# Self-attention: VectorE takes six more units of each head group into GpSimd's running sums of exponentials

### Which function is being tuned?

```python
B, S, E, H = 2, 2048, 512, 16          # head width 32
qkv = _lin(_ln(x, ln1_g, ln1_b), attn_qkv_w, attn_qkv_b)
q, k, v = jnp.split(qkv, 3, axis=-1)
scores = jnp.einsum('bhqd,bhkd->bhqk', q, k) * 32 ** (-0.5)
scores = jnp.where(jnp.tril(jnp.ones((S, S), bool)), scores, -jnp.inf)
w = jax.nn.softmax(scores, axis=-1)
out = jnp.einsum('bhqk,bhkd->bhqd', w, v)
```

### What does the change do?

Of each head group, VectorE adds one unit of chunk q = 1, two of q = 2 and three of q = 3 to `acc`, in addition to those that GpSimd adds. These six are no longer multiplied with ones on TensorE (48 units in the stage). VectorE makes the two half adds of a unit while it reads the items of the next unit: one after the items of the second head, one after those of the fourth. Each add, on either engine, waits until all earlier adds are done. The plan that spreads the items over the units counts the six as summed units.

```diff
     SUMMED = {1: (1, 1, 0, 0), 2: (2, 2, 1, 0), 3: (2, 2, 2, 1)}
+    BY_VECTOR = {1: (0, 0, 1, 0), 2: (0, 0, 1, 1), 3: (1, 1, 1, 0)}
...
     def summed_of(q):
         off = [k for k in order_of(q) if not is_diagonal(q, k)]
-        return [k for i, k in enumerate(off) if i % q < SUMMED[q][i // q]]
+        return [k for i, k in enumerate(off) if i % q < SUMMED[q][i // q] + BY_VECTOR[q][i // q]]
+
+    def by_vector(q, k):
+        i = [j for j in order_of(q) if not is_diagonal(q, j)].index(k)
+        return i % q >= SUMMED[q][i // q]
...
                     for half in range(2):
                         hs = slice(2 * half, 2 * half + 2)
+                        wait(pool, added, 2 * n + half)
                         if first is not None:
...
                         else:
-                            wait(pool, added, 2 * (n - 1) + half + 1)
                             before = acc[:, slot, hs, :]
...
-                at_unit = {unit_at[w, q, k]: n for n, (w, q, _, k, _) in enumerate(adds)}
+                at_unit = {unit_at[w, q, k]: n for n, (w, q, _, k, _) in enumerate(adds) if not by_vector(q, k)}
...
+                def add_half(n, half):
+                    w, q, _, k, _ = adds[n]
+                    slot, g = sum_number[w, q] % AR, unit_at[w, q, k]
+                    hs = slice(2 * half, 2 * half + 2)
+                    dve.wait_ge(added, 2 * n + half)
+                    dve.wait_ge(exp_done, g * HG + 2 * half + 2)
+                    dve.tensor_tensor(acc[:, slot, hs, :], acc[:, slot, hs, :], pt[:, g % PT, hs, :],
+                                      ALU.add).then_inc(added, 1)
+
+                at_unit = {unit_at[w, q, k] + 1: n for n, (w, q, _, k, _) in enumerate(adds) if by_vector(q, k)}
                 for i in BEFORE:
                     read(i)
                 for g in range(len(UNITS)):
-                    for lot in parts(g):
+                    for h, lot in enumerate(parts(g)):
                         for i in lot:
                             read(i)
+                        if g in at_unit and h % 2:
+                            add_half(at_unit[g], h // 2)
```

### What does the profiler show before the change?

The page is one execution under the profiler, slowest core; times in us unless marked ns, Lnnn a source line. Parts: engine busy times, 40 slices in busy tenths (PEclk is TensorE's granted clock), DMA queues, the critical chain, the costliest instruction groups (busy, mean ns, idle before and its releaser), DMA issues. The chain is left out here.

```text
span 3688.4 us, 56381 instructions
## 1 busy us (share of the span) xinstructions
PE 3547.5 (96%) x21224; PEld 2621.4 (71%) x21224; DVE 1894.8 (51%) x3925; ACT 1448.3 (39%) x2696; POOL 1193.5 (32%) x915
## 2 busy tenths in 40 slices
PE   8998999999999989999999999978999899999999
PEld 7987888888878854544544544447888778888887
DVE  6996333333322257666666666626777633333332
ACT  5776111111222225555555555544656541111111
POOL 3566200000221124545545445455555351000000
PEclk9999999999999979999999999989999999999999
DMA  3444111111245462313312322131222140100000
GB/s 116 137 124 132 58 52 51 50 56 56 64 146 186 179 155 70 90 44 79 90 45 76 90 57 64 27 103 54 71 80 82 58 140 35 35 34 34 34 34 23
DMA packets 227363, 286.67 MB, mean 78 GB/s; under 512 B 26390, under 2 KB 110102, under 8 KB 227120
## 3 DMA queue, kind: packets, MB, share of 16 engines
q1 hardware_dynamic: 222032, 275.52, 24.9%
q10 hardware_dynamic: 5088, 7.87, 0.8%
HBM read 173.49 MB, written 109.31 MB: 77 GB/s over the span
## 5 line engine op out<-in xcount | busy, mean ns | idle before, releaser
L1035 ACT ACTIVATE sa_pt<-sa_sc 128x512 f32<-128x512 f32 (+3 forms) x1280 | 607.6, 537 | 476.9 <-PE sa_sc L1099 471.0
L996 DVE TENSOR_REDUCE sa_part_max<-sa_mp 128x1 f32<-128x512 f32 x768 | 482.2, 682 | 157.3 <-PE sa_mp L1087 156.7
L1087 PE MATMUL sa_mp<-sa_ks,sa_qs 96*128 96x512 f32 (+3 forms) x1280 | 475.7, 391 | 23.0 <-DMA sa_qs<-qk 15.4
L1099 PE MATMUL sa_sc<-sa_qs,sa_ks 97*128 97x512 f32 (+3 forms) x1280 | 490.7, 401 | 7.2 <-ACT sa_pt L1035 5.7
L1099 PEld LDWEIGHTS sa_sc<-sa_qs,sa_ks 97*128 97x128 f32 x1280 | 238.6, 190 | 296.0 <-ACT sa_pt L1035 151.9
L999 DVE CUSTOM_DVE_ANT_0 sa_scrap<-sa_mp,sa_mask_row 128x128 bf16<-128x128 f32 (+3 forms) x512 | 234.9, 486 | 183.9 <-PE sa_mp L1087 180.0
L1087 PEld LDWEIGHTS sa_mp<-sa_ks,sa_qs 96*128 96x128 f32 x1280 | 247.4, 194 | 114.3 <-DVE sa_part_max L996 48.8
L332 ACT ACTIVATE b_ff_act_out<-b_banks,cols 128x512 f32<-128x512 f32 x128 | 88.3, 690 | 577.4 <-PE b_banks L82 577.4
L338 DVE CAST b_ff_h_hi<-b_ff_act_out 128x512 fp32r<-128x512 f32 x128 | 74.6, 583 | 457.7 <-ACT b_ff_act_out L332 457.7
L955 POOL TENSOR_TENSOR sa_acc<-sa_acc,sa_pt 128x1024 f32<-128x1024 f32 x128 | 301.7, 2380 | 20.5 <-ACT sa_pt L1035 19.6
L332 ACT ACTIVATE a_ff_act_out<-a_banks,cols 128x512 f32<-128x512 f32 x128 | 88.3, 690 | 557.9 <-PE a_banks L82 557.9
(11 more groups left out here) (241 smaller groups left out, 7747.2 us busy)
## 6 DMA issues: line engine op xcount, KB each, us to landing
sa_ks<-qk SPq DMA_DIRECT2D x90, 256.0 KB, 4.1
sa_qs<-qk SPq DMA_DIRECT2D x90, 256.0 KB, 4.6
a_ff_raw<-norm_t SPq DMA_DIRECT2D x64, 256.0 KB, 5.1
qk<-a_ff_w_hi SPq DMA_DIRECT2D x12, 1024.0 KB, 4.2
qk<-a_ff_w_lo SPq DMA_DIRECT2D x12, 1024.0 KB, 6.5
a_x_raw<-in_x_t SPq DMA_DIRECT2D x32, 256.0 KB, 3.7
a_res<-in_x SPq DMA_DIRECT2D x32, 256.0 KB, 3.5
y_a<-a_normed SPq DMA_DIRECT2D x32, 256.0 KB, 2.1
```

What stands on the lines that cost most here:

```text
L996: dve.tensor_reduce(found, mp[:, i % MP, 0:width], AX_X, ALU.max).then_inc(item_read, 1)
L1035: act.activation(pt[:, g % PT, h, start:CH], sc[:, (g * HG + h) % SC, start:CH], ACT.Exp, scale=SCALE).then_inc(exp_done, 1)
L1087: pe.matmul(mp[:, i % MP, 0:width], qs[0:STACK, n % QR, h, t * P:t * P + P], ks[0:STACK, u, h, block_ * CH:block_ * CH + width], start=Tru ...
L1099: pe.matmul(sc[:, (g * HG + h) % SC, start:CH], ks[0:STACK + 1, u, h, k * P:k * P + P], qs[0:STACK + 1, n % QR, h, start:CH], start=True, ...
```

### How fast was the old version?

| | |
|---|---|
| time, median of 3 runs | 3688.93 us (3687.18 to 3689.54) |
| the profiled execution: its own time, its span | 3690.18 us, 3688.4 us |
| TensorE (PE) busy | 3547.5 us, 96% of the span |
| VectorE (DVE) busy | 1894.8 us, 51% |
| ScalarE (ACT) busy | 1448.3 us, 39% |
| GpSimd (POOL) busy | 1193.5 us, 32% |
| mean granted TensorE clock | 0.984 |

### What happened to the run time?

New time over old: 1.0034, so close to no change.

The kernel with the change takes 3701.38 us (median of 7 runs, 3696.05 to 3702.66), the kernel before 3688.68 us (7 runs, 3686.86 to 3689.54). The ratio is 1.0034, with a 95% interval of 1.0022 to 1.0045. The forecast was 3671 us, within 3648 to 3696.

The account below looks back on a forecast made before the run. TensorE was taken to set the stage's time. Saving 41 us, less 25 us of idling (3.1 us in each of eight head groups), left 16 us, raised to 18 us for GpSimd catching up: 3671 us, range 3648 to 3696.

Parts of the forecast that it names:

- That TensorE bounds the stage and that the removed work lies on its path: In the stage, TensorE was said to be busy nearly throughout, with the removed multiplications with ones on its path.
- saving of 48 multiplications: On TensorE, each full unit without the multiplication with ones was to save 0.86 us, 41 us for 48 units.
- adds of the three units of q = 1 and q = 2: TensorE idling charged to these VectorE units in each head group: 0.3 us in all.
- adds of the three units of q = 3: TensorE idling charged to these VectorE units in each head group: 0.3, 1.0 and 1.5 us.
- extra gain because pauses let GpSimd catch up: TensorE's pauses were to let GpSimd catch up, raising the expected gain from 16 to 18 us.
- mostly absorbed: A VectorE half add that need not wait for GpSimd was to cost TensorE little, thanks to the item ring.
- The ring of three items: The item buffer between TensorE and VectorE was said to let TensorE run ahead about 2.3 us.
- The length of an add: A VectorE half add of 1024 elements was estimated at 1.15 us, from a 583 ns cast of 512 elements.
- The waits for GpSimd: In chunk q = 3, VectorE was to wait about 1 us at its second such unit and 2 us at its third.
- The way to the other side: Adds of 2 us or more beside GpSimd, or longer waits, make it 3710 us; slower was given chance 0.17.

### Why was the prediction wrong?

**The main cause.** The kernel became slower because VectorE's adds stand in the same queue as the reads that TensorE waits for. Taking the adds out of the changed kernel, and nothing else, brings it from 3701.4 to 3655.2 us: they cost 46.2 us, and the multiplications that they replace had cost 33.4 us. The difference is the 12.7 us of the result. A unit whose exponentials VectorE adds gives it 2.4 us of adds beside some four reads of items (the score tiles from which it takes maxima) of 0.68 us each, 5.1 us in a unit of about 3.4 us. With only three banks of items TensorE then stands still, for 0.60 and 1.01 us at one such place, and its weight loads wait 89.5 us for the item maxima in place of 48.8 us. The last head group shows the same from the other side: in its chunk q = 3 no item is left to read (the last read starts at 2395.5 us, the chunk's first product at 2408.5 us), and there the three units cost 1.0 us together in place of 3.1 us, although VectorE waits 10 to 12 us for the other engines before each of them.

**That TensorE bounds the stage and that the removed work lies on its path: right.** With the multiplications left out and no adds on VectorE, the kernel is 33.4 us faster than before.

**The sum, term by term.** The costs of the adds are read from two middle head groups of the changed kernel that ran at full clock, unit by unit against the kernel without the adds, times 8; the low clock is what is left of the 46.2 us. The last group costs less than the middle ones, 1.9 us in place of 4.4 us, so that the low clock may be up to 14 us.

| term | forecast | measured |
|---|---|---|
| saving of 48 multiplications | 41 us | 33.4 us |
| adds of the three units of q = 1 and q = 2 | 8 x 0.3 = 2.4 us | 8 x 1.2 = 10 us |
| adds of the three units of q = 3 | 8 x (0.3 + 1.0 + 1.5) = 22 us | 8 x (0.1 + 1.5 + 1.6) = 25 us |
| low clock behind the pauses | not in the sum | about 11 us |
| extra gain because pauses let GpSimd catch up | 2 us | none seen |

**The steps that failed.** Three terms carry most of the miss of 30 us: an add alone was said to be "mostly absorbed", the saving was taken too large, and the low clock was put at nothing without a reason. At full clock the change would have ended near 3690 us by this table, within the range of the forecast; the low clock takes it out.

**"An add alone is mostly absorbed": wrong.** The forecast charged 0.3 us in all to the three units of chunks q = 1 and q = 2, where VectorE does not wait for GpSimd. They cost 1.2 us, 0.84 us of it the single unit of q = 1. The ring of three items was taken as 2.3 us of slack. Part of it was already in use before the change, when TensorE's weight loads waited 48.8 us for item reads; how much was free at these units was not measured. With the second half add of each unit cut to 8 columns, the unit of q = 1 cost 0.3 us and the whole kernel took 3674.0 us, so 27.4 of the 46.2 us hang on the second half.

**The size of the saving, forecast as 48 x 0.86 = 41 us: too large.** It was 33.4 us (with the new plan of items in it), 4.3 us in each middle head group in place of 5.2 us. The weight loads wait somewhat longer for item reads even without the adds (78.7 us in place of 68.1 us, over both kinds of read). That this is the whole of the missing 8 us was not tested.

**What the forecast left out: the low clock.** Behind such pauses TensorE's granted clock falls to 1.2 GHz for some microseconds. In the profiled execution the lower clock amounts to 12 us, in five places, and the middle head groups that hold one of them last 135.6 to 138.1 us in place of 135.3 us. In a typical run the mean clock is 0.980 in place of 0.984, which over 3700 us is about 15 us (time at the lower clock costs nothing while TensorE waits anyway). In a middle group at full clock the change takes 135.3 us and the kernel before 135.2 us, so there the pauses alone use up the saving. In the last group, where few items are left, the change is ahead (117.8 us from its first to its last product with the values, 121.6 us before). The link between pause and clock is shown by place alone: with the items spread over the units by the plan of the kernel before (3712.5 us), the pauses grow in chunk q = 2, up to 1.37 us at once, and the low clock appears there, in seven of eight groups. Within the stage the kernel without adds and the kernel before have no low clock, and their matmuls never wait over 0.3 us for the read of an item. The Trainium skill, page "TensorE: Matmul & The Clock Gate", section "A second HAM failure mode: psum-queue depth-cycling", tells of a kernel in which frequent short idle times between groups of matmuls make the clock swing between its two levels. The trace agrees in part: pauses of 0.6 and 1.0 us come before the low clock, but the same pause of 1.0 us in two other groups is followed by none.

**The length of an add, 1.15 us by estimate: nearly right.** It measured 1.21 to 1.23 us in most cases and 1.27 us in the mean, up to 1.70 us beside GpSimd's select or its multiplication into `att`.

**The waits for GpSimd, forecast as about 1 and 2 us: shorter, and the charge for them about right.** They measured 0.77 and 1.36 us at the second and third unit of q = 3. These units cost 1.5 and 1.6 us against a forecast of 1.0 and 1.5 us. That the waits are the reason is shown only in part. The first of the three, which has no wait, cost 0.1 us. With the second half adds cut short, the third unit kept a wait of about 1.6 us and cost 1.3 us, while the second lost wait and cost together. With the adds put into a tile of their own, so that neither engine waits for the other, the second unit cost the same 1.5 us, its adds being longer, and the kernel took 3714.7 us. So the waits cannot be taken away by themselves. The Trainium skill, page "SBUF — State Buffer", section "Who interferes with whom", has the reason that fits: a VectorE instruction with two inputs in SBUF (the memory on the chip that holds these tiles) contends with a GpSimd instruction that reads SBUF. The trace agrees: begun just behind the start of a GpSimd add, which takes 2.38 us alone, a VectorE add took 3.37 us in place of 1.22 us. The order that the waits enforce keeps the adds of the two engines apart in the change.

**The way to the other side was named, but by another road.** The forecast gave 3710 us if the adds took 2 us or more beside GpSimd, or waited longer for it, and each unit then cost TensorE 1.3 us for 0.86 us saved. Neither condition came: the adds took 1.27 us and the waits were shorter than forecast. That the result lies near this figure is chance. Measured, it was 46.2 / 48 = 0.96 us lost for 33.4 / 48 = 0.70 us saved.

### What carries over to other kernels?

Moving work from the busiest engine to one that is half idle is free only if the work fits between the instructions for which the busiest engine waits. Compare the queue's work over one unit with the unit's length, and count a ring as slack only as far as it isn't used yet. Where the helper serves a dense matmul stream, add the price of TensorE's clock: here the low clock behind pauses of about a microsecond made some 11 of the 46 us, nearly the whole slowdown. A run in which the helper's new work alone is left out tells saving and cost apart at once.

### What did the runs show that was not expected?

- Taking waits away made the kernel slower. With VectorE's adds in a tile of their own and no wait between the two engines, the kernel took 3714.7 us, the mean VectorE add went from 1.27 to 1.56 us, single ones to 3.4 us.
- Cutting the adds into twice as many pieces, meant to make them easier to absorb, cost 31 us more (3732.3 us): 0.77 us for 512 elements in place of 1.27 us for 1024, and a first piece that stands earlier.
- The same pause doesn't always bring the low clock. In two head groups of the profiled execution TensorE stood still for 1.0 us at the same place, and the clock stayed at 2.4 GHz. The kernel in which the third VectorE unit of q = 3 was multiplied with ones again spread over 17 us from run to run (3681.57 to 3698.35 us), along with its mean clock (0.985 to 0.979); beside it the kernel before spread over 8 us (3685.75 to 3693.80 us, 0.985 to 0.982).
